# Value products moved directly behind the scores of their step in a fused ViT layer

**Profiler page.** How to read it: one execution, slowest core, us unless ns; L and a number is a source line. 1 busy time by engine, 2 the same in 40 slices (tenths; PEclk the granted TensorE clock), 3 DMA queues, 4 the chain that set the end, 5 groups by cost and what they waited for, 6 DMA issues and landing times. The chain is left out here.

```text
span 1604.3 us, 44631 instructions
## 1 busy us (share of the span) xinstructions
PE 1503.3 (94%) x13094; PEld 1239.9 (77%) x13094; DVE 1163.2 (73%) x6064; ACT 660.1 (41%) x1465; POOL 830.4 (52%) x1950
## 2 busy tenths in 40 slices
PE   5789999999999999999999999999689999999978
PEld 4667777777777777777777777777589999999967
DVE  3578877877768877688676888765268888888851
ACT  1234454444544445444454444533333333333321
POOL 4345655555545555455464556543255656666530
PEclk9799999999989999899898999999989999999989
DMA  5566455655556545575545765452251112111100
GB/s 183 113 122 135 102 112 120 127 123 97 119 110 126 127 97 115 106 132 128 97 100 103 132 134 106 79 83 40 58 174 49 56 44 59 44 52 51 48 27 8
DMA packets 79139, 153.98 MB, mean 96 GB/s; under 512 B 12850, under 2 KB 53465, under 8 KB 78553
## 3 DMA queue, kind: packets, MB, share of 16 engines
q1 hardware_dynamic: 78906, 151.17, 44.2%
HBM read 59.47 MB, written 19.46 MB: 49 GB/s over the span
## 5 line engine op out<-in xcount | busy, mean ns | idle before, releaser
L659 ACT ACTIVATE probsT<-ps_t 128x536 f32<-128x536 f32 x384 | 236.3, 615 | 320.2 <-PE ps_t L550 320.2
L469 PE MATMUL ps_c<-conv_w,x 128*128 128x192 f32 (+1 forms) x1536 | 329.8, 348 | 20.6 <-POOL v L389 13.4
L774 DVE CUSTOM_DVE_ANT_0 junk<-ps_s,mask 128x128 f32<-128x128 f32 x768 | 218.5, 285 | 157.9 <-issue 155.8
L435 POOL TENSOR_TENSOR pool_carrier<-eps 1x1 f32<-1x1 f32 x384 | 70.3, 183 | 412.7 <-ACT probsT L659 412.7
L776 DVE CUSTOM_DVE_ANT_0 junk<-ps_s,mask 70x198 f32<-70x198 f32 x768 | 272.5, 355 | 0.2 <-issue 0.2
L1037 POOL TENSOR_TENSOR hidden_lo<-hidden,hidden_hi 128x384 fp32r<-128x384 f32 x192 | 199.3, 1056 | 133.5 <-DVE hidden_hi L1175 133.5
L469 PEld LDWEIGHTS ps_c<-conv_w,x 128*128 128x128 f32 (+1 forms) x1536 | 231.4, 173 | 47.4 <-issue 23.3
L439 POOL TENSOR_SCALAR_AFFINE_SELECT probsT<-probsT 128x256 f32<-128x256 f32 (+1 forms) x768 | 250.6, 345 | 0.0
L1123 ACT ACTIVATE hidden<-f_ps,b 128x384 f32<-128x384 f32 x192 | 111.8, 582 | 236.1 <-PE f_ps L1072 208.6
L1089 PE MATMUL f_ps<-w_parts,hidden_hi 128*128 128x384 f32 x576 | 182.3, 366 | 15.1 <-DVE result L1189 14.6
L1072 PE MATMUL f_ps<-f_zT,w_hi 128*128 128x384 f32 x576 | 180.0, 340 | 3.5 <-DVE f_zT L1168 3.5
(11 more groups left out here) (154 smaller groups left out, 2963.4 us busy)
## 6 DMA issues: line engine op xcount, KB each, us to landing
x<-in_x SPq DMA_DIRECT2D x64, 594.0 KB, 5.7
qk<-qk_high SPq DMA_DIRECT2D x256, 148.5 KB, 5.7
qk<-qk_low SPq DMA_DIRECT2D x128, 148.5 KB, 7.4
hres<-h SPq DMA_DIRECT2D x32, 384.0 KB, 5.1
f_h<-h_patch SPq DMA_DIRECT2D x32, 288.0 KB, 2.9
out<-result SPq DMA_DIRECT2D x64, 96.0 KB, 1.7
h_patch<-hres SPq DMA_DIRECT2D x64, 91.5 KB
a<-in_a SPq DMA_DIRECT2D x2, 2880.0 KB
```

The costliest lines, as they stand in the source:

```text
L469: mm = pe.matmul(ps_c[0:rows, t * D:(t + 1) * D], x[:, a, c, at:at + rows], conv_w[:, c, :], start=(c == 0), stop=(c == KC - 1))
L659: act.activation(probsT[:, p_slot(image, p), :, :], ps_t[:, :, 0:T + T1], ACT.Exp, scale=SCALE)\
L774: dve.tensor_tensor_reduce(junk[0:T0, e, 0:T0], ps_s[e][0:T0, 0:T0], mask0[:, :], -1.0, 1e38, ALU.add, ALU.min, negmax[0:T0, a, 0, e, p:p ...
```

**Timings so far.**

| what | value |
|---|---|
| time, median of 3 | 1608.75 us (1604.56 to 1609.37) |
| the profiled execution: its own time / span of its trace | 1606.04 / 1604.3 us |
| TensorE matmul busy, whole span | 1503.3 us, 94% |
| VectorE / ScalarE / GpSimd busy | 73% / 41% / 52% |
| TensorE matmul busy, 400 to 600 us | 195.67 of 200 us, granted clock 0.97 |
| TensorE idle, 400 to 1000 us | 11.3 us in 5 stretches |
| one pair: first V matmul of a pair to that of the next (602.22, 634.02) | 31.80 us |
| scores to value products, first start to first start (609.53, 609.86) | 0.33 us |
| scores to `z_transpose` / to `qk_project` (604.30, 604.62; 624.42, 624.78) | 0.32 / 0.36 us |
| value products to what follows (605.12, 605.72; 625.88, 626.47) | 0.60 / 0.59 us |

**Task.**

```python
# 64 images, 198 tokens, width 192, 12 heads of 16; float32
h = concat(cls_tok, patch_embedding(x) + pos_emb)           # [64, 198, 192]
z = layernorm(h)
q, k, v = z @ Wq.T + bq, z @ Wk.T + bk, z @ Wv.T + bv       # per head
q, k = apply_rope(q), apply_rope(k)
scores = einsum('bhqd,bhkd->bhqk', q, k) / sqrt(16)         # causal mask
attn = softmax(scores)
out = einsum('bhqk,bhkd->bhqd', attn, v)                    # the value products
h = h + out @ Wo.T + bo
h = h + ffn(layernorm(h))                                   # patch MLP, and experts for 6 class tokens
```

**Change tried.** In the order in which TensorE issues a step, groups 1 and 2 of the value products now come directly behind the step's scores, ahead of `qk_project`, `v_project` and `z_transpose`. Group 0 stays behind these. The orders of the other engines are as they were. The order within a step differs from before in two of the 12 steps, 3 and 11.

```diff
                 for s in range(SLOTS):
                     for i, p in images_due(SCORES_AT, pair, s):
                         scores(i, p)
+                    for i, g in images_due(VALUES_AT, pair, s):
+                        if g > 0:
+                            values_of(i, g)
                     for q, t in pairs_due(QK_AT, pair, s):
                         qk_project(q, t)
                     for q, a in pairs_due(V_AT, pair, s):
@@
                     for q, k in pairs_due(Z_AT, pair, s):
                         z_transpose(q, k)
                     for i, g in images_due(VALUES_AT, pair, s):
-                        values_of(i, g)
+                        if g == 0:
+                            values_of(i, g)
```

**Outcome.** Run time went down by 1.3%.

The kernel after takes 1588.92 us (median of 6, 1584.09 to 1589.57) against 1608.41 us (median of 6, 1597.69 to 1615.91) before: ratio 0.987, 95% interval 0.9845 to 0.9894. That is 19.5 us less, over three times the 5.8 us that were forecast, and outside the range.

What follows compares the result with a forecast made beforehand. TensorE was taken as the bound, busy 195.67 of 200 us in the attention phase. Both borders going saves 0.20 us a pair, in some 29 pairs 5.8 us, giving 1603 us, range 1597 to 1610.

Steps and rivals of the forecast that it cites:

- borders between groups of matmuls: Steps 3 and 11: value products cost about 0.10 us more behind a projection or transposes; 0.20 us a pair to go.
- The two borders: Step 3's transposes take 0.50 us before value products, against 0.40; step 11's last projection product 0.28 us, against 0.18.
- The rival by which the border cost reappears elsewhere: Where projection and transposes now follow values, any switch costs the same; time stays near 1609 us; within 0.3%, chance 0.38.
- The feared one, of scores for row maxima behind a later rotation: With the rival, later rotation delays row maxima and scores 0.2 us a pair, 6 us: 1615 us; slower, chance 0.10.
- its 0.41 us of idle time: VectorE's idle time ahead of the next row maxima, said to just fit a rotation beginning about 0.4 us later.

**Why the direction was right and the size wrong.**

**The main cause.** The gain comes mostly from the turns of the loop, where a pass of its body ends and the next begins, and not from the borders between groups of matmuls. At each turn TensorE idled 2.28 us in the mean and its clock then fell to 0.50, in four of the seven turns traced for 10.2 us. With the new order it idles 1.79 us, and the low clock lasts 3.4 us or, once each, 6.8 us and not at all. The pairs that hold a turn make 14.7 of the 17.0 us by which the two spans differ. With the loop written out the idle stretches and the low clock behind them are gone, and the kernel before goes from 1607.4 to 1569.4 us. Two runs show the turns' part of the gain without the borders: with the order changed in step 11 alone, the last step of the loop body, which makes the pairs without a turn no faster, the kernel took 1590.5 us; and with the old order and two convolution products done twice directly ahead of each turn it took 1590.9 us, 1.1% less than before, though it does more.

**Why the idle time got shorter.** In the old order the first matmul behind a turn came 3.84 us after the start of step 11's convolution, which follows the value products. It came after 3.89 us when that convolution was cut by 0.65 us, and after 3.85 us when it was lengthened by 0.65 us. So the idle time is what is left of a nearly fixed delay after the work issued ahead of the turn. The change puts 1.0 us of projection behind the value products in this place; measured from the end of the value products, the delay grew to 4.26 us, and the idle time shrank by 0.49 us.

The DMA records show where the delay begins: with a load of instructions. The queue that carries 16 KB of instructions at a time made 109 loads in the kernel before and 93 in the same kernel written out (queue, packets, MB, share; one load for every 254 matmuls and weight loads of TensorE between 200 and 900 us of the latter):

```profile
q8 instruction: 109, 1.79, 0.6%
...
q8 instruction: 93, 1.52, 0.5%
```

At all 42 turns traced in six kernels such a load starts 2.68 to 3.19 us before the first matmul behind the turn (2.83 us in the mean), and the five loads that took longest, 1.25 to 1.44 us in place of 0.88 to 1.16, go with the five longest of these delays, 3.04 us and more. The idle time is what remains of these 2.8 us after the work still to run when the load starts: in the mean 0.53 us in the old order, 1.04 in the new one and 1.19 in the old one with two products done twice. With four convolution products left out ahead of the turn TensorE had already idled for 0.14 us when the load began. With the loop written out, none of the 52 loads between 250 and 890 us is followed by idle time of TensorE over 0.5 us. No run changed the load by itself, so that it sets the delay is inferred from this agreement. Why only 0.51 us more work stands behind its start in the new order stays open.

**Where the prediction failed.** It said that TensorE is the bound with hardly a gap, and that the change could only gain or lose by borders or by a wait that it makes. This step failed: it put the turns of the loop at nothing, and the seven pairs that hold one went from 262.0 to 247.3 us. The gaps were in its own table, 11.3 us in five stretches from 400 to 1000 us, and so was the granted clock of 0.97. It did not ask what stands directly ahead of those gaps, nor what the clock does behind them. Step 11, one of the two steps changed, is the last of the loop body.

**What held.** Value products behind scores instead of behind a projection or transposes were to save 0.20 us a pair, 5.8 us in all. With the loop written out in both orders a pair went from 31.86 to 31.61 us, and the whole from 1569.4 to 1562.4 us. The two borders gave 0.19 us of this; that the sum came near is partly luck, as two borders that the forecast did not have (the convolution and the output projection, which no longer follow value products, 0.16 us less) outweigh the value products' later start (0.07 us). The rival by which the border cost reappears elsewhere fell with that: projection and transposes follow value products after the same 0.60 us.

**What did not hold in the looped kernel.** There the borders gave only 0.08 us a pair, some 2.3 us in 29 pairs by estimate, so that the time fell clearly is luck: the reason given for it is worth a small part of the 19.5 us. Moved ahead of the projection, the value products of step 11 wait for GpSimd's mask: in 18 of 20 pairs they start 0.48 to 0.64 us after their scores, not 0.33. This wait was not foreseen. The feared one, of scores for row maxima behind a later rotation, came once from 250 to 890 us, for 0.2 us: VectorE used up its 0.41 us of idle time.

**What to carry to other kernels.**

Look at what stands at the end and the start of a loop body before weighing a change of order in it: an idle stretch of 2 us at each turn of the loop, and the slow clock behind it, cost this kernel some 38 us, and moving 1.0 us of matmuls to the end of the body took part of it away, writing the loop out all of it. Idle time of the bounding engine with no releaser named is a lead, and should be followed to the granted clock behind it and to the loads of instructions in the DMA records. Work taken out directly ahead of such a stretch brought no gain here.

**What the runs showed of the hardware.**

A turn of the loop left TensorE idle for 1.15 to 3.13 us in 42 turns of six traces. The Trainium skill, "Advanced Engine Details and Errata", section "Control Flow Timing", gives about 108 ns for a compare-and-branch. The 1.15 to 3.13 us here are those of a whole turn, with a load of instructions 2.68 to 3.19 us before the first matmul; no run here shows the branch by itself.

Behind these 42 turns the low clock came in lengths of 3.4, 6.8 and 10.2 us, or not at all. It came behind all twelve turns with 2.25 us or more of idle time, and behind one of the nine with 1.45 us or less. In all nine cases of 10.2 us TensorE started again 0.45 us or more after the clock fell; in the other 19 it started at most 0.27 us after the fall, or before it. The clock showed two levels only, 1.00 and 0.50 (values between them are stretches that hold both). The Trainium skill, "TensorE: Matmul & The Clock Gate", section "What's actually happening", says the same of the levels, and that activity releases a throttled default state; these traces agree, as in all 28 cases the clock rose again while TensorE was at work.

The kernel before spread over 18 us in its runs on one chip (1597.7 to 1615.9), and the two kernels with the loop written out over 0.9 and 1.3 us.
